# Layer 0 attention scores from 64-row tiles instead of stacked 128-row tiles

## The diff under test

The queries and keys of a pair, high and low, lie unstacked in whole tiles of 128 partitions, written by one eviction and one subtraction per pair. A score tile is then four passes for each of the two heads, with 64 rows each: high x high, high x low, low x high, and a pass of ones against the row of negated maxima. To bring the maxima's row to partitions 0 and 64, their transposition takes a 128-column tile with columns 0 and 64 filled, and all 128 rows are evicted. The DMAs between partitions and the selector rows are gone; layer 1's selectors come with its masked keys, and its queries have a buffer of their own.

```diff
-        qk = sb("qk", [P, 2, 4, 2, S], F32R)
+        qk = sb("qk", [P, 2, 2, 2, S], F32R)
+        mrow = sb("mrow", [P, 2, S], F32R)
+        onesr = sb("onesr", [P, P], F32R)
+        xs = sb("xs", [P, 2, S], F32R)
...
-        nm0 = sb("nm0", [P, 2, NC, 2])
+        nm0 = sb("nm0", [P, NC, P])
...
# sync queue
-            def proj0(ph, p):
...
-                    sp.dma_start(as32(qk[0:64, i, 2, h, :]), as32(qk[r, i, 0, h, :])
-                                 ).then_inc(dup0[i][h].sem, 16)
...
# GpSimd, layer 1
-                    pool.tensor_scalar(K1[g % 2][0:96, h, :], as32(ks[:, :]), mask[:, h:h + 1], 1.0,
+                    pool.tensor_scalar(K1[g % 2][:, h, :], as32(ks[:, :]), mask[:, h:h + 1], 1.0,
...
# ScalarE
             def proj0(ph, p):
                 act.wait_ge(proj0_ps.sem, proj0_ps.at(ph.path, ph.k, p))
-                u, i = unit(ph, "proj0", p), p % 2
-                for k in range(2):
-                    for h in range(2):
-                        r = slice(64 * h, 64 * h + 64)
-                        act.activation(qk[r, i, k, h, :], u[r, k, :], COPY).then_inc(hi0_up.sem, 1)
+                act.activation(qk[:, p % 2, 0, :, :], unit(ph, "proj0", p)[:, :, :], COPY).then_inc(hi0_up.sem, 1)
 
             def mt0(ph, p):
                 act.wait_ge(mt0_ps.sem, mt0_ps.at(ph.path, ph.k, p))
-                u = unit(ph, "mt0", p)
-                act.activation(qk[64:66, p % 2, 2, :, :], u[0:2, 0, :].unsqueeze(1).broadcast_to([2, 2, S]),
-                               COPY).then_inc(m0_up.sem, 1)
+                act.activation(mrow[:, p % 2, :], unit(ph, "mt0", p)[:, 0, :], COPY).then_inc(m0_up.sem, 1)
...
# VectorE
             def proj0(ph, p):
-                t, i = ph.k, p % 2
-                u = unit(ph, "proj0", p)
-                for h in range(2):
-                    r, o = (slice(0, 64), slice(64, 128)) if h == 0 else (slice(64, 128), slice(0, 64))
-                    dve.wait_ge(hi0_up.sem, hi0_up.at(ph.path, t, 4 * p + h))
-                    dve.tensor_tensor(qk[o, i, 0, h, :], u[r, 0, :], as32(qk[r, i, 0, h, :]), ALU.subtract
-                                      ).then_inc(lo0_up.sem, 1)
-                for h in range(2):
-                    r = slice(64 * h, 64 * h + 64)
-                    dve.wait_ge(hi0_up.sem, hi0_up.at(ph.path, t, 4 * p + 2 + h))
-                    dve.tensor_tensor(qk[0:64, i, 3, h, :], u[r, 1, :], as32(qk[r, i, 1, h, :]), ALU.subtract
-                                      ).then_inc(lo0_up.sem, 1)
+                i = p % 2
+                dve.wait_ge(hi0_up.sem, hi0_up.at(ph.path, ph.k, p))
+                dve.tensor_tensor(qk[:, i, 1, :, :], unit(ph, "proj0", p)[:, :, :], as32(qk[:, i, 0, :, :]),
+                                  ALU.subtract).then_inc(lo0_up.sem, 1)
 
             def max0(ph, p, k):
...
-                dve.tensor_reduce(nm0[:, p % 2, k, :], unit(ph, "max0", p, k)[:, :, :], X,
+                dve.tensor_reduce(nm0[:, k, 0:65:64], unit(ph, "max0", p, k)[:, :, :], X,
                                   ALU.max, negate=True).then_inc(max0_up.sem, 1)
...
# TensorE
             def mt0(ph, p):
...
-                    i = pe.transpose(u[0:2, 0, c * P:(c + 1) * P], nm0[:, p % 2, c, :], ident[:, :])
+                    i = pe.transpose(u[:, 0, c * P:(c + 1) * P], nm0[:, c, :], ident[:, :])
...
             def sc0(ph, p, jc):
...
-                for h in range(2):
-                    pe.wait_ge(dup0[b][h].sem, dup0[b][h].at(ph.path, t, 32 * (p // 2) + 31))
-                for h in range(2):
-                    c = slice(jc * P, (jc + 1) * P)
-                    mm(u[:, h, :], qk[:, b, 1, h, c], qk[:, b, 0, h, :], stop=False)
-                    i = mm(u[:, h, :], qk[0:96, b, 3, h, c], qk[0:96, b, 2, h, :], start=False)
+                c = slice(jc * P, (jc + 1) * P)
+                for kl, ql in ((0, 0), (0, 1), (1, 0)):
+                    for h in range(2):
+                        r = slice(64 * h, 64 * h + 64)
+                        mm(u[:, h, :], qk[r, b, kl, 1, c], qk[r, b, ql, 0, :], start=kl == ql, stop=False)
+                for h in range(2):
+                    r = slice(64 * h, 64 * h + 64)
+                    i = mm(u[:, h, :], onesr[r, :], mrow[r, b, :], start=False)
                 i.then_inc(sc0_ps.sem, 1)
```

More of the change, by code:

```diff
@@ L317, in build_program @@
         rev = sb("rev", [P, E0])
-        mask = sb("mask", [96, HG])
+        mask = sb("mask", [P, HG])
         neghalf = sb("neghalf", [P, NC])
@@ L354, in build_program @@
         oh = sb("oh", [P, NC, E0])
-        ks = sb("ks", [96, S], F32R)
+        ks = sb("ks", [P, S], F32R)
         rz1 = sb("rz1", [P, NC, HG])
@@ L365, in build_program @@
         V1 = V[:, :, :].rearrange("p c (h m) -> p c h m", h=H1)
-        X1 = [qk[:, i, 0, 0, :] for i in range(2)]
-        K1 = [qk[:, i, 2:4, :, :].rearrange("p a b n -> p (a b) n") for i in range(2)]
+        X1 = [xs[:, i, :] for i in range(2)]
+        K1 = [qk[:, i, :, :, :].rearrange("p a b n -> p (a b) n") for i in range(2)]
         OT = [oT[:, 0:2, :].rearrange("p a n -> p (a n)")[:, 0:S + 2 * P],
@@ L416, in build_program @@
         s_const = sem("constants")
+        s_ones0 = sem("rounded_ones")
         s_gconst = sem("pool_constants")
-        s_sel = sem("selector_rows")
         s_th = sem("tanh_c")
@@ L456, in build_program @@
         v0_up = signal("v0_up", 2, 2)
-        hi0_up = signal("hi0_up", 4 * PAIRS, 4 * PAIRS)
+        hi0_up = signal("hi0_up", PAIRS, PAIRS)
         m0_up = signal("m0_up", PAIRS, PAIRS)
@@ L477, in build_program @@
         hlo_up = {n: signal(f"hlo_up{n}", 1, int(n < 2)) for n in (0, 2, 3)}
-        lo0_up = signal("lo0_up", 4 * PAIRS, 4 * PAIRS)
+        lo0_up = signal("lo0_up", PAIRS, PAIRS)
         max0_up = signal("max0_up", 4 * PAIRS, 4 * PAIRS)
@@ L519, in build_program @@
         x_in = signal("x_in", 16, 16)
-        dup0 = [[signal(f"dup0_{i}{h}", 32 * PAIRS // 2, 32 * PAIRS // 2) for h in range(2)] for i in range(2)]
         stored = signal("stored", 32, 0, 16)
@@ L533, in freed_by @@
             if k == "proj0":
-                return lo0_up, 4 * s[1] + 3
+                return lo0_up, s[1]
             if k == "max0":
@@ L665, in load @@
                 sp.dma_start(xin[:, :, :], xv[ph.col]).then_inc(x_in.sem, 16)
-            def proj0(ph, p):
-                t, i = ph.k, p % 2
-                for h in range(2):
-                    r, o = (slice(0, 64), slice(64, 128)) if h == 0 else (slice(64, 128), slice(0, 64))
-                    sp.wait_ge(hi0_up.sem, hi0_up.at(ph.path, t, 4 * p + h))
-                    sp.dma_start(as32(qk[0:64, i, 2, h, :]), as32(qk[r, i, 0, h, :])
-                                 ).then_inc(dup0[i][h].sem, 16)
-                    sp.wait_ge(hi0_up.sem, hi0_up.at(ph.path, t, 4 * p + 2 + h))
-                    sp.dma_start(as32(qk[o, i, 1, h, :]), as32(qk[r, i, 1, h, :])
-                                 ).then_inc(dup0[i][h].sem, 16)
             def down(ph, n):
@@ L685, in down @@
                         sp.wait_ge(stored.sem, 16 + 32 * OWN)
-            run(sp, {"init": init, "expert": expert, "load": load, "proj0": proj0, "down": down})
+            run(sp, {"init": init, "expert": expert, "load": load, "down": down})
         @block.gpsimd
@@ L711, in _ @@
             pool.memset(cs[:, 0, :], 0.0).then_inc(s_gconst, 1)
+            pool.memset(nm0[:, :, :], 0.0).then_inc(s_gconst, 1)
             pool.memset(rawt, 0.0).then_inc(s_tab, 1)
@@ L784, in proj1 @@
                 pool.wait_ge(lo1_up.sem, lo1_up.at(ph.path, t, 2 * g + 1))
+                pool.wait_ge(s_rows, 3)
                 for h in range(HG):
-                    pool.tensor_scalar(K1[g % 2][0:96, h, :], as32(ks[:, :]), mask[:, h:h + 1], 1.0,
+                    pool.tensor_scalar(K1[g % 2][:, h, :], as32(ks[:, :]), mask[:, h:h + 1], 1.0,
                                        ALU.mult, ALU.mult).then_inc(km_up.sem, 1)
@@ L795, in gu @@
                                    ).then_inc(hs_up.sem, 1)
-            pool.wait_ge(s_gconst, 21)
+            pool.wait_ge(s_gconst, 22)
             run(pool, {"scb": scb_step, "xp": xp, "ln": ln,
@@ L810, in init @@
                 if n == 0:
[L811 to L814, removed]
+                    act.wait_ge(s_const, 1)
+                    act.activation(onesr[:, :], ones[:, :], COPY).then_inc(s_ones0, 1)
                 if n == 1:
@@ L818, in init @@
                         act.activation(w0[:, 0, q], raw0[:, q], COPY).then_inc(s_whi, 1)
[L819 to L822, removed]
             def ht(ph, l):
@@ L919, in proj1 @@
                 act.wait_ge(km_up.sem, km_up.at(ph.path, t, HG * g - 1))
-                act.activation(ks[:, :], u[0:96, 1, :], COPY).then_inc(hi1_up.sem, 1)
+                act.activation(ks[0:96, :], u[0:96, 1, :], COPY).then_inc(hi1_up.sem, 1)
             def mt1(ph, g):
@@ L984, in _ @@
             dve.memset(ones[:, :], 1.0).then_inc(s_const, 1)
```

(29 more changed lines are left out.)

## The program it belongs to

```python
def _L0_attn_ref(x, Wq, Wk, Wv, Wout, bout):
    ...
    q = (x @ Wq).reshape(b, n, h, dh).transpose(0, 2, 1, 3)   # h = 8, dh = 64
    k = (x @ Wk).reshape(b, n, h, dh).transpose(0, 2, 1, 3)
    v = (x @ Wv).reshape(b, n, h, dh).transpose(0, 2, 1, 3)
    sim = jnp.einsum('bhid,bhjd->bhij', q, k) * SCALE
    attn = jax.nn.softmax(sim, axis=-1)
    out = jnp.einsum('bhij,bhjd->bhid', attn, v)
    ...
    return out @ Wout + bout
```

## Baseline

| | before |
|---|---|
| time, median of 3 runs | 630.3 us (629.81 to 631.24) |
| the profiled execution's own time | 629.36 us |
| its span, slowest of 8 cores | 627.5 us |
| busy TensorE / weight loads | 90% / 56% |
| busy VectorE / ScalarE / GpSimd | 64% / 58% / 42% |
| chain that ended last: TensorE / VectorE / ScalarE | 57% / 21% / 12% |
| granted TensorE clock, by core | 0.958 to 0.971 |

### One profiled run, no edit

How to read it: one execution, slowest core, us unless ns; L and a number is a source line. 1 busy time by engine, 2 the same in 40 slices (tenths; PEclk the granted TensorE clock), 3 DMA queues, 4 the chain that set the end, 5 groups by cost and what they waited for, 6 DMA issues and landing times.

```text
span 627.5 us, 8463 instructions; the slowest of 8 cores (622.3 to 627.5 us)
## 1 busy us (share of the span) xinstructions
PE 566.7 (90%) x2924; PEld 352.4 (56%) x2924; DVE 403.1 (64%) x736; ACT 367.1 (58%) x551; POOL 264.6 (42%) x217
## 2 busy tenths in 40 slices
PE   6698999989998899998889888888999997989996
PEld 6443455444544345544455444445766776878885
DVE  4657867787676857658675665966563356655554
ACT  5457875776575556474544565475556645555553
POOL 2144644555455533275320212222433444556664
PEclk7889999999997999699997899999999998999999
DMA  4324833233210111100000000000000000000000
GB/s 122 78 60 112 251 101 95 62 85 99 64 32 2 35 38 35 33 1 0 1 2 1 1 1 1 1 2 1 1 1 1 0 2 2 1 17 1 2 1 17
DMA packets 16147, 21.35 MB, mean 34 GB/s; under 512 B 2369, under 2 KB 9826, under 8 KB 16098
## 3 DMA queue, kind: packets, MB, share of 16 engines
q1 hardware_dynamic: 16098, 20.74, 12.4%
HBM read 11.79 MB, written 0.55 MB: 20 GB/s over the span
## 4 chain that ended last, share of the span: by engine, by line
PE 57%; DVE 21%; ACT 12%; issue 7%; POOL 1%; DMA 1%; SPq 0%; POOLq 0%; ACTq 0%; DVEq 0%
PE ring L1344 34%; PE O L1344 11%; PE Y L1344 9%; DVE nm L1089 3%; DVE nm L1216 3%; DVE qk L1078 2%; ACT qk L855 2%; ACT qk L860 2%; DVE qk L1083 2%; PE Y L1440 1%; DVE st L1042 1%; ACT Pt L871 1%; ACT nrm L840 1%; DVE oT L1109 1%; ACT th L965 1%
## 5 line engine op out<-in xcount | busy, mean ns | idle before, releaser
L1344 PE MATMUL ring<-qk 128*128 128x512 f32 (+2 forms) x640 | 183.8, 438 | 24.0 <-ACT qk L924 8.3
L1344 PEld LDWEIGHTS ring<-qk 128*128 128x128 f32 (+2 forms) x640 | 99.7, 194 | 110.4 <-issue 69.3
L794 POOL TENSOR_TENSOR hs<-hs,th 128x512 f32<-128x512 f32 x64 | 92.5, 1446 | 106.9 <-DVE th L1292 106.8
L1344 PE MATMUL O<-Pt,V 128*64 128x512 f32 (+1 forms) x512 | 107.6, 632 | 4.8 <-ACT hs L881 2.7
L1216 DVE TENSOR_REDUCE nm<-ring 128x2 f32<-128x1024 f32 x64 | 76.9, 1221 | 37.7 <-PE ring L1344 37.3
L871 ACT ACTIVATE Pt<-ring 128x1024 f32<-128x1024 f32 x64 | 65.4, 1023 | 52.0 <-PE ring L1344 51.6
L1292 DVE SCALAR_TENSOR_TENSOR th<-th,ring 128x512 f32<-128x512 f32 x64 | 44.0, 687 | 80.7 <-ACT th L965 80.7
L1089 DVE TENSOR_REDUCE nm<-ring 128x2 f32<-128x1024 f32 x64 | 75.0, 1217 | 31.9 <-PE ring L1344 31.8
L934 ACT ACTIVATE Pt<-ring 128x1024 f32<-128x1024 f32 x64 | 65.1, 1023 | 39.5 <-PE ring L1344 39.5
L753 POOL TENSOR_TENSOR PS<-PS,Pt 128x1024 f32<-128x1024 f32 x32 | 76.3, 2385 | 22.1 <-ACT Pt L871 21.1
L962 ACT ACTIVATE hs<-ring 128x512 f32<-128x512 f32 x64 | 38.2, 597 | 72.0 <-PE ring L1344 72.0
(11 more groups left out here) (188 smaller groups left out, 711.3 us busy)
## 6 DMA issues: line engine op xcount, KB each, us to landing
qk<-qk SPq DMA_DIRECT2D x64, 128.0 KB, 2.3
wgu<-wgu SPq DMA_DIRECT2D x8, 512.0 KB, 3.8
wd<-wd SPq DMA_DIRECT2D x8, 256.0 KB, 3.9
biasd<-tabx SPq DMA_DIRECT2D x1, 2048.0 KB, 10.0
xin<-x SPq DMA_DIRECT2D x4, 256.0 KB, 4.0
Pt<-wqkv SPq DMA_DIRECT2D x1, 768.0 KB, 7.2
Pt<-wmod SPq DMA_DIRECT2D x2, 256.0 KB, 5.0
out<-acc SPq DMA_DIRECT2D x4, 128.0 KB, 1.8
```

The costliest lines, as they stand in the source:

```text
L794: pool.tensor_tensor(hs[:, turn(ph, n), :], hs[:, turn(ph, n), :], th[:, n % 2, :], ALU.mult).then_inc(hs_up.sem, 1)
L1344: return pe.matmul(o, lhsT, rhs, start=start, stop=stop, **k)
```

## Expected

The prediction took TensorE to bound layer 0, though not alone, with some 14 us of gaps. TensorE gaining about 3 us and some 6 us of gaps closed gave 630.3 - 9 = 621 us, range 606 to 638.

## On the chip

The edit saved 2.6% of the run time.

| | before | after |
|---|---|---|
| time, median, timed side by side | 631.25 us | 615.01 us |
| ratio after / before | | 0.9743 (95% interval 0.9725 to 0.9761) |
| span of the profiled execution, slowest core | 627.5 us | 613.0 us |
| busy VectorE / ScalarE | 403.1 / 367.1 us | 376.9 / 336.6 us |
| busy TensorE | 566.7 us | 562.5 us |

The change made the kernel faster by 2.6%, about 16 us; the forecast was 9 us. A single disturbed execution on either side is left out of the ratio.

What follows compares the result with a forecast made beforehand.

Steps and rivals of the forecast that it cites:

- The durations: Per pair of heads: four evictions become one near 1.0 us, four subtractions one near 1.3, maxima's row about 0.6 us.
- If two row halves run together: Score tiles on TensorE: eight 64-row products then take four slots, as four full products did; 0.255 us per slot.
- The slower case: TensorE's paired passes cost 0.33 us throughout, not 0.255: 19 us added, 643 us in all; chance of slower overall 0.29.
- TensorE gains about 3 us: Where 64-row and full products meet: 6 us saved at the maxima, about 3 us lost between scores and value products.
- were hidden: DMAs between partitions: they go with the change, but were claimed to be hidden already; no gain counted.
- The shorter hand-overs close some 6 us of the gaps: TensorE's gaps in layer 0, some 14 us over the layer: shorter hand-overs from projection to scores close some 6 us.
- the chain from projection to scores: Hand-over through ScalarE's evictions and VectorE's subtractions, per pair of heads: claimed to lose about 1 us.
- the maxima's eviction directly ahead of the scores: ScalarE's eviction of the row of maxima, directly ahead of the next scores: claimed to lose 0.4 us.
- VectorE and ScalarE are only two thirds busy: Layer 0: both engines claimed two thirds busy, mattering only through the hand-over from projection to scores.

## Afterwards

### Why the prediction was right, and its main term too small

The main cause of the gain of 16.2 us (2.57%, interval 2.39 to 2.75%) is the shorter work of ScalarE and VectorE at the border between two pairs of heads. With the evictions, the subtractions and the maxima's row put back to their old length, and the 64-row passes and the missing DMAs kept, the kernel took 629.21 us, 0.34% under the kernel before: 14.2 of the 16.2 us are gone. With the eviction alone cut in four again it took 629.84 us, with the subtraction alone 635.90 us.

- The durations held. One ScalarE eviction of 1.02 us for four of 0.59 (forecast 1.0), one subtraction of 1.22 us for four of 0.69 (forecast 1.3), and 0.60 us for the row of maxima (forecast 0.6).
- "If two row halves run together" held. Ten 64-row products start within 1.26 us, 0.25 us for a pair, the price of a full product. The slower case, 0.33 us for every pair and 19 us more in all, did not come. It was read from two pairs of maxima that took 0.66 us ahead of 128-row products; in the changed kernel two pairs ahead of 128-row products again take 0.66 us (181.81 to 182.47 us), and pairs ahead of 64-row ones 0.25 us each.
- "TensorE gains about 3 us" held roughly. Score tiles behind maxima take 0.1 to 0.2 us less and the others up to 0.11 us more, 2 to 4 us in all as an estimate; the run that kept only TensorE's side and the missing DMAs was 2 us under the kernel before.
- The DMAs "were hidden": this held. The kernel before without them took a ratio of 0.9982 (0.9957 to 1.0008).
- "The shorter hand-overs close some 6 us of the gaps" is the term that was mis-sized, and the prediction gave no working for it: it is worth about 14 us. In nine of the sixteen pairs, at full clock, TensorE's gaps fell from 7.72 to 1.36 us, which is already the 6 us forecast for the whole layer. Two more parts lie outside these pairs; the mark is the sum over a pair's weights, which each pair passes once. The first pair's sum came 4.25 us sooner: its row of maxima had stood behind the second pair's four evictions, TensorE stood 2.54 us for it and stands 0.88 us now, and the products behind the old gap ran at half clock. Between the tenth and the eleventh pair's sum 4.79 us were won on the slowest core, 1.8 us of them without the clock and 3.0 us from a half-clock stretch that five of the eight cores did not have. The forecast has no term for the granted clock.
- The path was drawn too short. The prediction put the gain on the chain from projection to scores (1 us) and on the maxima's eviction directly ahead of the scores (0.4 us). The second is worth little: at double length it left the nine pairs as they were (133.38 against 133.30 us). The first is not mainly a chain of data. In the nine pairs TensorE waited 3.4 us for the eviction of the value products, which depends on no projection but stands behind it in ScalarE's list. And 1.48 us of idle sums added per pair to VectorE's list behind the subtraction, which delay no hand-over, cost 14.1 us, since the maxima are reduced later and hold PSUM buffers that long.
- "VectorE and ScalarE are only two thirds busy" misread VectorE: in the batch shown it is busy 50.03 of 66 us, 76%. Its list had less room than the prediction took it to have.

The costs do not add: four evictions cost 14.8 us and four subtractions 20.9 us, but both together, handed over piece by piece, 14.2 us. The traces suggest a reason. Handed over by pieces the two overlap, and VectorE starts 0.6 us after ScalarE rather than 1.06 us. What can be compared is the time from the start of a pair's eviction until VectorE is free of the pair's subtraction (and of the added sum). Its median is 2.28 us in the changed kernel, 3.41 us with both in pieces, 3.67 us with four evictions, 3.68 us with the added sum and 3.85 us with four subtractions; the kernels took 615.0, 629.2, 629.8, 629.1 and 635.9 us. A later VectorE goes with a longer time in nearly the same order, though not in proportion. That this alone sets the time was not tried.

### What to carry to other kernels

Where engines work fixed lists in order, the worth of a shorter operation is not read from the chain of data that it belongs to, nor from its engine's busy share (58% and 64% here): look at what stands behind it in the list, and which buffer that holds. Merging four evictions of 64 partitions by 512 into one of 128 by 1024 left the work the same and took 1.3 us out of ScalarE's list, sixteen times; undoing only this lost nearly the whole gain, and undoing only the merged subtraction lost more than all of it. So neither is worth much without the other here: test such merges together, and choose the layout of the products so that they are possible. Check a wait that the profile puts down to "issue" by taking away the suspect: the DMAs looked guilty here, and were not.

### What was not expected of the hardware

- Eviction times on ScalarE here go by columns and not by partitions: 512 columns took 0.59 us on 64 partitions and 0.60 us on 128, and 1024 columns 1.02 us on 2 partitions and on 128. VectorE's subtraction took 0.69 us at 64x512 and 1.22 us at 128x1024. On both engines four times the data cost about 1.75 times the time.
- Two products of 64 rows on different halves cost together what one of 128 rows costs (0.25 us at 512 columns, fp32r).
- The same gap can leave the cores at different clocks. Behind 1.92 us of standing in the kernel before, the products of cores 3 and 7 ran at once at the lower of the two levels (granted clock 0.5, 1.2 GHz), for 6.8 us on core 3; five cores with the same gap went on at the upper level. After a gap of 0.79 us no core fell there. So a gap can cost more than itself, and the profile of one core does not tell how often.
